# Conditional adapter, 16 batches: which queue issues the stores of the first result chunks

## The chip, the cores and the metric

The kernel runs on one core of one Trainium2 chip. The metric is the device time of one launch in microseconds (us). Everything is float32. All matrix products run on TensorE (PE), transposes and sums on VectorE (DVE), the ReLU on ScalarE (ACT). Transfers are issued by SyncE (SP) and by ACT, each on a DMA queue of its own: in the profile q1 is SP's and q10 is ACT's. Both queues are worked off by the same 16 DMA engines.

## The reference

The kernel computes an adapter whose two weight matrices are made anew for each of 16 batches from a condition vector of 128 numbers:

```
dWd = ((h @ Wdd.T + bdd) * 0.1).reshape(16, 128, 512)      # Wdd: 65536 x 128, 33.6 MB
dWu = ((h @ Wdu.T + bdu) * 0.1).reshape(16, 512, 128)      # Wdu: 65536 x 128, 33.6 MB
down = relu(einsum('bld,bnd->bln', x, Wd + dWd) + bd)      # x: 16 x 512 x 512, 16.8 MB
up   = einsum('bln,bdn->bld', down, Wu + dWu) + bu
result = x + up                                            # 16.8 MB
```

Wdd, Wdu and x are each read once and the result is written once, about 101 MB in all.

## The kernel before

**The data.** Wdd and Wdu are cut into 32 tiles each of 128 x 2048 numbers (1024 KB). Two tiles make a pair: 8 matmuls, which the trace shows as two records each, write 128 x 1024 numbers to `gen_ps`, DVE transposes them and writes the scaled sum with the base weights (`L299`, `L302`). x lies transposed in SBUF as four chunks of 128 columns (c = 0 to 3) by 16 batches, and the batches are handled in three groups of 6, 6 and 4. The result is written in place: `add_xs` (`L318`) adds product and bias onto x in `x_sb`, chunk by chunk, and counts `out_ready` up by one for each batch. Everything of one chunk is 4.19 MB; the store of a group of 6 batches is 1536 KB, of 4 batches 1024 KB.

**The order of the work.** PE first makes the down weights from Wdd (`gen_wdd`, `L183`), with the down products (`L203`) between. From then on it alternates, in an order written out by hand: `gen_wdu(m)` makes weights from Wdu tiles 2m and 2m + 1 (`L193`), and `ups(c, first, end)` computes the up products of chunk c for some batches (`L215`, one matmul, again two records, for each batch). Chunk c needs the weights of its own four pairs, `gen_wdu(4c)` to `gen_wdu(4c + 3)`. After `gen_wdu(13)` five batches are computed, after the others four or three; after `gen_wdu(15)` the last 3 batches of chunk 2 and the 16 of chunk 3 follow. DVE runs the same list.

**The ring.** Wdu tiles land in a ring of five buffers. SP issues the load of tile t (`L118`) when PE has used tile t - 5, so `load_wdu(31)` waits for the first tile of `gen_wdu(13)`, tile 26. After its last load SP goes on to its stores.

**The stores.** `store(eng, c, g, b, n)` (`L99` to `L104`) makes the engine `eng` wait until n batches of group g of chunk c are done and issues their store. The queues keep their program order: on ACT stand, behind the 16 ReLUs, the stores (0,0), (0,1), (0,2), (1,0), (2,1), (2,2), (3,0), (3,1), and group 2 of chunk 3 in two halves of 512 KB, and then the wait for all 13 stores. On SP stand (1,1), (1,2) and (2,0) behind the last Wdu load. The pairs are chunk and group.

Of the kernel before, what the change touches and what calls it, by code (L numbers as in the profile page):

```python
# [30 lines left out]
def build(nc, wdd, wdu, bases, small, x, out):  # L31
# [4 lines left out]
    with ExitStack() as ctx:  # L36
# [42 lines left out]
        def x_at(g, c, b, n):  # L79

            at = ((FIRST[g] * DCH) + c * GROUP[g] + b) * SEQ
            return x_sb[:, at:at + n * SEQ]
# [6 lines left out]
        def wdd_slot(k):  # L89
            at = SLOT_OF[k] * 4 * TILE  # L90
            return x_sb[:, at:at + 4 * TILE]
# [7 lines left out]
        def store(eng, c, g, b, n):  # L99
            eng.wait_ge(out_ready, c * BATCH + FIRST[g] + b + n)  # L100
            at = (c * BATCH + FIRST[g]) * P * SEQ
            here = out[at:at + GROUP[g] * P * SEQ].rearrange("(p b l) -> p b l", p=P, b=GROUP[g])
            eng.dma_start(here[:, b:b + n, :], x_at(g, c, b, n).rearrange("p (b l) -> p b l", b=n))\
                .then_inc(out_stored, 16)  # L104

        def loads_and_stores(sp):
            def load_x(g, c, n):

                at = (FIRST[g] * DCH + c * GROUP[g]) * SEQ * P
                size = n * GROUP[g] * SEQ  # L110
                sp.dma_start(x_sb[:, at // P:at // P + size],
                             x[at:at + P * size].rearrange("(p n) -> p n", p=P)).then_inc(x_loaded[g][c], 16)

            def load_wdu(t):
                if t >= RING:

                    sp.wait_ge(wdu_used, t - RING + 1)
                sp.dma_start(ring[:, t % RING, :], wdu[t]).then_inc(wdu_loaded[t % RING], 16)  # L118

            def load_wdd(k):  # L120

                at = k * 4 * TILE * P
                sp.dma_start(wdd_slot(k), wdd[at:at + 4 * TILE * P].rearrange("(p n) -> p n", p=P))\  # L123
                    .then_inc(wdd_loaded[SLOT_OF[k]], 16)

            def load_wdd_end(e):

                at = (PAIRS - 2 + e) * 2 * TILE * P
                sp.dma_start(ring[:, 2 * e:2 * e + 2, :], wdd[at:at + 2 * TILE * P]
                             .rearrange("(p t n) -> p t n", p=P, t=2)).then_inc(wdd_end_loaded[e], 16)  # L130

            sp.dma_start(raw[:, 0:2, :], bases[0]).then_inc(bases_loaded, 16)  # L132
            for k in range(SLOTS):
                load_wdd(k)
            for k in range(SLOTS, 6):

                sp.wait_ge(generated, 2 * (k - 3) + 2)
                load_wdd(k)
            load_x(0, 0, 2)
            sp.wait_ge(generated, 8)  # L140
            load_wdd(6)

            sp.wait_ge(generated, 10)
            load_x(0, 2, 1)
            load_wdd_end(0)
            load_wdd_end(1)
            load_x(0, 3, 1)
            sp.wait_ge(generated, 12)
            load_x(1, 0, 2)

            sp.wait_ge(generated, PAIRS - 1)
            load_wdu(0)
            load_wdu(1)
            load_x(1, 2, 2)
            sp.wait_ge(generated, PAIRS)
            load_wdu(2)
            load_wdu(3)
            load_x(2, 0, 2)
            load_wdu(4)
            load_wdu(5)  # L160
            load_x(2, 2, 2)
            for t in range(6, TILES):
                load_wdu(t)

            store(sp, 1, 1, 0, 6)
            store(sp, 1, 2, 0, 4)
            store(sp, 2, 0, 0, 6)
# [188 lines left out]
        def activations_and_stores(act):  # L356
            act.dma_start(small_sb[:, :], small).then_inc(small_loaded, 16)
            act.wait_ge(small_loaded, 16)

            act.wait_ge(generated, PAIRS - 1)  # L360
            act.dma_start(raw[:, 2:4, :], bases[1]).then_inc(up_bases_loaded, 16)
            def relu(b):
                act.wait_ge(down_done, b + 1)
                nc.scalar.activation(neck[:, b, :], main_ps[b % MAIN_BANKS][:, :], ACT.Relu, bias=bd_col)\  # L364
                    .then_inc(relu_done, 1)

            for b in range(BATCH):
                relu(b)
            store(act, 0, 0, 0, 6)
            store(act, 0, 1, 0, 6)  # L370
            store(act, 0, 2, 0, 4)
            store(act, 1, 0, 0, 6)
            store(act, 2, 1, 0, 6)
            store(act, 2, 2, 0, 4)
            store(act, 3, 0, 0, 6)
            store(act, 3, 1, 0, 6)
            store(act, 3, 2, 0, 2)
            store(act, 3, 2, 2, 2)
            act.wait_ge(out_stored, 16 * 13)

        loads_and_stores(nc.sync)
        products(nc.tensor)
        weights_and_sums(nc.vector)
        activations_and_stores(nc.scalar)


# [42 lines left out]
```

## Time and profile before

| | |
|---|---|
| median of 3 runs | 243.94 us (243.9 to 245.48) |
| the profiled execution, own time | 243.56 us |
| its span | 242.1 us |
| PE busy | 186.9 us (77%) |
| PE weight loads (PEld) | 62.0 us (26%) |
| DVE busy | 118.6 us (49%) |
| ACT busy | 12.3 us (5%) |
| DMA, mean over the span | 421 GB/s |
| q1 (SP), q10 (ACT) | 88.61 MB, 13.13 MB |

The span is what the profiler saw of the core from its first to its last event; the own time of the same execution is 1.46 us longer. Busy shares are of the span. The DMA digit of a slice is the mean busy share of the 16 DMA engines in tenths. The page gives the median time from issue to landing for each kind of transfer; a single transfer's is in the trace. Landing means that the transfer's semaphore has its last increment.

### The profile page before, as it was taken

Reading aid. Unit: us, or ns where it says so; the run is one execution under the profiler, and the core shown is the slowest. Engines: PE = TensorE matmul, PEld = TensorE weight load, DVE = VectorE, ACT = ScalarE, POOL = GpSimd, SP = SyncE. Lnnn points to the kernel's source line nnn. Section 1 sums busy time; section 2 is a strip of 40 time slices with the busy share of each in tenths; the row PEclk is TensorE's granted clock in tenths of the full one; section 3 lists DMA queues with packets and bytes.
Section 4 is the critical chain, followed back from the end, with each engine's and each line's share of the span. In section 5 each row is a group of like instructions: output and inputs, shape, how many; then the busy total and the mean of one; then the engine's idle time right before and its main releaser. Section 6 shows DMA issues by size and latency. Waiting matters only on the chain.

```text
span 242.1 us, 1839 instructions
## 1 busy us (share of the span) xinstructions
PE 186.9 (77%) x768; PEld 62.0 (26%) x768; DVE 118.6 (49%) x130; ACT 12.3 (5%) x17; POOL 0.2 (0%) x4
## 2 busy tenths in 40 slices
PE   0066644666469898669999999999857999999990
PEld 0011110101114232324343333333212332333440
DVE  1005626056270154310302133899764798989981
ACT  0000000000000002330042022000000000000000
POOL 0000000000000000000000000000000000000000
PEclk9999979659899999999999999999997999999999
DMA  8999999999999999999999999999999999999998
GB/s 312 439 428 433 433 433 430 428 433 433 430 414 420 425 430 438 432 397 457 391 432 436 410 425 416 422 418 434 430 425 422 424 427 420 425 429 422 425 398 348
DMA packets 9223, 101.84 MB, mean 421 GB/s; under 512 B 1152, under 2 KB 1152, under 8 KB 1664
## 3 DMA queue, kind: packets, MB, share of 16 engines
q1 hardware_dynamic: 7488, 88.61, 86.5%
q10 hardware_dynamic: 1728, 13.13, 12.9%
q8 instruction: 6, 0.10, 0.2%
q14 instruction: 1, 0.01, 0.0%
HBM read 84.95 MB, written 16.78 MB: 420 GB/s over the span
## 4 chain that ended last, share of the span: by engine, by line
DMA 48%; PE 47%; DVE 1%; SPq 1%; issue 0%
DMA x_sb<-x 24%; PE main_ps L215 18%; PE main_ps L203 16%; DMA x_sb<-wdd 13%; DMA ring<-wdu 11%; PE gen_ps L193 9%; PE gen_ps L183 5%; DVE turned L299 1%; SPq L123 0%; SPq L118 0%; DVE x_sb L318 0%; SPq L132 0%
## 5 line engine op out<-in xcount | busy, mean ns | idle before, releaser
L299 DVE STREAM_TRANSPOSE turned<-gen_ps 128x1024 f32<-128x1024 f32 x32 | 40.0, 1250 | 106.4 <-PE gen_ps L183 56.5
L183 PE MATMUL gen_ps<-x_sb,small_sb 128*32 128x512 f32 x224 | 37.0, 791 | 38.9 <-DMA x_sb<-wdd 26.5
L203 PE MATMUL main_ps<-x_sb,neck 128*128 128x512 f32 x128 | 57.3, 599 | 5.6 <-DMA x_sb<-x 5.5
L215 PE MATMUL main_ps<-neck,wu 128*128 128x512 f32 x128 | 59.4, 612 | 0.0
L318 DVE SCALAR_TENSOR_TENSOR x_sb<-main_ps,small_sb,x_sb 128x512 f32<-128x512 f32 x64 | 44.5, 745 | 1.6 <-PE main_ps L215 0.2
L193 PE MATMUL gen_ps<-ring,small_sb 128*32 128x512 f32 x256 | 31.8, 606 | 5.1 <-DMA ring<-wdu 5.1
L203 PEld LDWEIGHTS main_ps<-x_sb,neck 128*128 128x128 f32 x128 | 23.6, 190 | 39.6 <-issue 31.1
L215 PEld LDWEIGHTS main_ps<-neck,wu 128*128 128x128 f32 x128 | 23.8, 194 | 36.1 <-issue 30.1
L183 PEld LDWEIGHTS gen_ps<-x_sb,small_sb 128*32 128x32 f32 x224 | 7.3, 129 | 67.5 <-issue 42.0
L302 DVE SCALAR_TENSOR_TENSOR wu<-turned,base 128x512 f32<-128x512 f32 x16 | 16.9, 1054 | 0.6
L302 DVE SCALAR_TENSOR_TENSOR neck<-turned,base 128x512 f32<-128x512 f32 x16 | 16.8, 1051 | 0.5
L193 PEld LDWEIGHTS gen_ps<-ring,small_sb 128*32 128x32 f32 x256 | 6.4, 109 | 27.8 <-issue 20.8
L364 ACT ACTIVATE neck<-main_ps,small_sb 128x512 f32<-128x512 f32 x16 | 11.0, 688 | 46.0 <-PE main_ps L203 46.0
L286 DVE SCALAR_TENSOR_TENSOR base<-wu 128x512 f32<-128x512 f32 x2 | 1.4, 694 | 9.6 <-DMA wu<-bases 9.6
L364 ACT ACT_TABLE_LOAD x1 | 1.3, 1283 | 92.0 <-PE gen_ps L183 92.0
L183 PE MATMUL gen_ps<-ring,small_sb 128*32 128x512 f32 x32 | 3.8, 597 | 0.1
L183 PEld LDWEIGHTS gen_ps<-ring,small_sb 128*32 128x32 f32 x32 | 0.9, 109 | 2.8 <-issue 2.8
L418 POOL MEMSET const-bfloat16-1.0<- 128x1 bf16 x1 | 0.1, 102 | 0.0
L418 POOL MEMSET const-uint8-127<- 128x1 uint8 x1 | 0.1, 102 | 0.0
L418 POOL MEMSET const-float32-0.0<- 128x1 f32 x1 | 0.1, 99 | 0.2 <-issue 0.2
L418 POOL MEMSET const-float32-1.0<- 128x1 f32 x1 | 0.1, 99 | 0.0
## 6 DMA issues: line engine op xcount, KB each, us to landing
ring<-wdu SPq DMA_DIRECT2D x32, 1024.0 KB, 12.8
x_sb<-wdd SPq DMA_DIRECT2D x7, 4096.0 KB, 24.6
x_sb<-x SPq DMA_DIRECT2D x3, 3072.0 KB, 30.3
out<-x_sb ACTq DMA_DIRECT2D x6, 1536.0 KB, 10.1
ring<-wdd SPq DMA_DIRECT2D x2, 2048.0 KB, 31.3
x_sb<-x SPq DMA_DIRECT2D x2, 2048.0 KB, 26.0
x_sb<-x SPq DMA_DIRECT2D x2, 1536.0 KB, 31.1
out<-x_sb SPq DMA_DIRECT2D x2, 1536.0 KB, 14.3
```

The costliest lines, as they stand in the source:

```text
L183: last = nc.tensor.matmul(gen_ps[QUAD * j:QUAD * j + QUAD, h * BANK:h * BANK + BANK], cond_t, wdd_cols(p, h, j), start=True, stop=True)
L193: last = nc.tensor.matmul(gen_ps[QUAD * j:QUAD * j + QUAD, h * BANK:h * BANK + BANK], cond_t, ring[:, t % RING, j * BANK:(j + 1) * BANK], ...
L203: last = nc.tensor.matmul(main_ps[b % MAIN_BANKS][:, :], neck[:, b, k * NECK:(k + 1) * NECK], x_col(k, b), start=(k == 0), stop=(k == DCH ...
L215: nc.tensor.matmul(main_ps[(BATCH + u) % MAIN_BANKS][:, :], wu[:, c % 2, b, :], neck[:, b, :], start=True, stop=True).then_inc(up_done, 1)
L286: nc.vector.scalar_tensor_tensor(out=base[:, :], in0=raw[:, 2 * which + 1, :], scalar=DELTA_SCALE, in1=raw[:, 2 * which, :], op0=ALU.mult, ...
L299: nc.vector.transpose(turned[:, :], gen_ps[:, :]).then_inc(gen_turned, 1)
L302: nc.vector.scalar_tensor_tensor(out=dst, in0=delta, scalar=DELTA_SCALE, in1=base[:, col:col + 2 * PER].unsqueeze(1) .to_broadcast([P, BAT ...
L318: nc.vector.scalar_tensor_tensor(out=x_col(c, b), in0=main_ps[(BATCH + u) % MAIN_BANKS][:, :], scalar=small_sb[:, BU + c:BU + c + 1], in1= ...
L364: nc.scalar.activation(neck[:, b, :], main_ps[b % MAIN_BANKS][:, :], ACT.Relu, bias=bd_col)\
L418: nc = bacc.Bacc("TRN2", target_bir_lowering=False, num_devices=1, dynamic_dma_scratch_size=1024)
```

## The change

Four stores move from ACT's list to SP's, ahead of the three that already stand there: (0,0), (0,1), (0,2) and (1,0), 5632 KB in all. They are issued on q1 behind `load_wdu(31)`. The total number of stores, their sizes and what each waits for are as before, and so is the rest of ACT's list.

```diff
@@ -162,6 +162,10 @@
             for t in range(6, TILES):
                 load_wdu(t)
 
+            store(sp, 0, 0, 0, 6)
+            store(sp, 0, 1, 0, 6)
+            store(sp, 0, 2, 0, 4)
+            store(sp, 1, 0, 0, 6)
             store(sp, 1, 1, 0, 6)
             store(sp, 1, 2, 0, 4)
             store(sp, 2, 0, 0, 6)
@@ -366,10 +370,6 @@
 
             for b in range(BATCH):
                 relu(b)
-            store(act, 0, 0, 0, 6)
-            store(act, 0, 1, 0, 6)
-            store(act, 0, 2, 0, 4)
-            store(act, 1, 0, 0, 6)
             store(act, 2, 1, 0, 6)
             store(act, 2, 2, 0, 4)
             store(act, 3, 0, 0, 6)
```

## Rows read from the trace of the kernel before

**Rows 1.** Page: DMA busy in 40 slices; HBM traffic.
```profile
DMA  8999999999999999999999999999999999999998
...
HBM read 84.95 MB, written 16.78 MB: 420 GB/s over the span
```

**Rows 2.** Chain of waits (start us, us, what), one step in the Wdu stage.
```profile
167.07 16.04 DMA ring<-wdu
```

**Rows 3.** Stretches: busy us of each engine, clock granted, DMA share, GB/s.
```profile
145.00:160.00 15.00, 15.00 (x68) 5.16 (x59) 10.25 (x12) 1.38 (x2) 0.00 (x0) 1.00 1.01 418
161.10:216.50 55.40, 50.34 (x211) 16.62 (x204) 43.11 (x53) 0.00 (x0) 0.00 (x0) 0.97 1.01 426
180.00:190.00 10.00, 6.91 (x28) 2.37 (x28) 4.91 (x6) 0.00 (x0) 0.00 (x0) 0.83 1.01 424
230.00:236.00 6.00, 6.00 (x16) 2.58 (x14) 5.25 (x8) 0.00 (x0) 0.00 (x0) 1.00 0.94 397
```

**Rows 4.** Timeline, PE and DVE: start us, us, engine, line, operation.
```profile
160.46 1.92 PE L193 MATMUL gen_ps<-ring,small_sb 128*32 128x512 f32 x16
165.94 1.93 PE L193 MATMUL gen_ps<-ring,small_sb 128*32 128x512 f32 x16
...
206.26 1.92 PE L193 MATMUL gen_ps<-ring,small_sb 128*32 128x512 f32 x16
212.60 1.92 PE L193 MATMUL gen_ps<-ring,small_sb 128*32 128x512 f32 x16
218.09 1.92 PE L193 MATMUL gen_ps<-ring,small_sb 128*32 128x512 f32 x16
219.94 16.58 PE L215 MATMUL main_ps<-neck,wu 128*128 128x512 f32 x38
222.34 14.97 DVE L318 SCALAR_TENSOR_TENSOR x_sb<-main_ps,small_sb,x_sb 128x512 f32<-128x512 f32 x19
```

**Rows 5.** Loads of tiles 14, 15 and 31: issue instruction, then time to landing.
```profile
L118 SPq DMA_DIRECT2D ring<-wdu x1: 328/328/328, 151.5 to 151.5; - x1
DMA to landing us min/median/max: 9.6/9.6/9.6
L118 SPq DMA_DIRECT2D ring<-wdu x1: 327/327/327, 156.1 to 156.1; - x1
DMA to landing us min/median/max: 7.5/7.5/7.5
L118 SPq DMA_DIRECT2D ring<-wdu x1: 328/328/328, 207.4 to 207.4; - x1
DMA to landing us min/median/max: 9.1/9.1/9.1
```

**Rows 6.** Stores of result chunk 3, groups 0 and 1, read in the same way.
```profile
L103 ACTq DMA_DIRECT2D out<-x_sb x1: 338/338/338, 228.8 to 228.8; - x1
DMA to landing us min/median/max: 7.2/7.2/7.2
L103 ACTq DMA_DIRECT2D out<-x_sb x1: 339/339/339, 233.9 to 233.9; - x1
DMA to landing us min/median/max: 5.7/5.7/5.7
```

**Rows 7.** Issues by kind in the DMA view: KB each, us to landing.
```profile
wu<-bases SPq DMA_DIRECT2D x1, 512.0 KB, 3.4
```

**Rows 8.** First and third stores, and the DMA queues in 163.5 to 164.
```profile
160.66 77.02 ACTq L103 DMA_DIRECT2D out<-x_sb  x10
...
L103 ACTq DMA_DIRECT2D out<-x_sb x2: 338/338/339, 172.9 to 188.6; - x2
...
q10 hardware_dynamic: 9, 0.11, 52.4%
```

**Rows 9.** DMA queues in 165 to 170 us: packets, MB, share of 16 engines.
```profile
q10 hardware_dynamic: 102, 1.11, 51.9%
q1 hardware_dynamic: 138, 1.03, 48.8%
```

## The prediction

> **What bounds the kernel now.** The page first: the 16 DMA engines are at 9 tenths or more in all but the first and the last slice [rows 1], so the sum of the transfers sets the time, and an idle DMA engine anywhere is lost for good. The page also shows 16.78 MB written. Then the chain of waits: in the Wdu stage it passes through transfers, among them a load that is followed for 16.04 us [rows 2]. Then the stretches: DMA moves 418 GB/s while only loads run and 426 GB/s from 161.1 to 216.5 us, where four stores run beside them [rows 3]. In that second stretch PE is busy for 50.34 of 55.40 us, and from 180 to 190 its granted clock averages 0.83, so part of the 2.4 GHz level was lost to the 1.2 GHz level behind the waits. PE is held up there, but the DMA engines are not.
>
> PE's loss comes from the timeline [rows 4]. `gen_wdu(6)` and `gen_wdu(7)` start at 160.46 and 165.94 us, one period of 5.48 us apart. Undisturbed, `gen_wdu(13)` would start six periods later, at 165.94 + 6 x 5.48 = 198.8 us; it starts at 206.26. PE loses 7.5 us there, because the loads wait beside the stores: the four stores share the DMA engines about evenly with the loads (51.9% and 48.8% [rows 9]).
>
> **What the change moves.** ACT loses four issues, at 160.66 us, one between, at 172.9 and at 188.6 [rows 8]; they cost it 0.34 us each, and nothing of ACT's was waiting behind them but later stores. SP gets four issues of about 0.43 us behind the last load, 1.7 us, while that load is still on its way; it is behind 2.5 us of transfer, so this costs nothing; were the load already in, it would cost up to 0.4 us before the first store flows. Their waits are met before SP gets there: the last of the four was ready at 188.6 us even in the slow schedule. ACT's next store, (2,1), waits for batch 12 of chunk 2 and comes earlier with PE. The 5632 KB (5.77 MB) of the four stores no longer stand beside the loads but behind them.
>
> **Step 1, the loads run alone.** Tile 14 lands at 151.5 + 9.6 = 161.1 us and tile 15 at 156.1 + 7.5 = 163.6 [rows 5]: 2.5 us for 1.05 MB, the pace of the loads alone (418 GB/s [rows 3]). At this pace the 17 tiles 15 to 31 are in at 161.1 + 17 x 2.5 = 203.6 us, if none is issued too late. Before, tile 31 landed at 207.4 + 9.1 = 216.5.
>
> **Step 2, PE runs without a wait and now gates the loads.** PE uses two tiles in 5.48 us, the loads bring two in 5.0 us, so the lead of the issues over the queue melts by 0.5 us in each period. At tile 15 it is 161.1 - 156.1 = 5.0 us. Tile 31 is issued when PE is done with the first tile of `gen_wdu(13)`, at 198.8 + 1.1 = 199.9 us (before, 206.26 and 207.4 [rows 4, 5]). Tile 30 would land at 201.1, so the lead is then 1.2 us. No PE wait comes back: tile 31 is needed at `gen_wdu(15)`, which starts at 198.8 + (218.09 - 206.26) = 210.7 us.
>
> **Step 3, the price of a short lead.** Call H the lead below which the DMA engines run dry. The trace of before never has the load queue that empty, so H is bounded. From below: store (3,1) was issued at 233.9 us, (3,0) landed at 228.8 + 7.2 = 236.0 and (3,1) at 233.9 + 5.7 = 239.6 [rows 6]; a lead of 2.1 us and 3.6 us for 1.57 MB, the full pace, so 2.1 us is enough, and H may be less, down to nothing. From a cold queue: 512 KB landed 3.4 us after issue [rows 7], 1.25 us of it transfer at 420 GB/s, which leaves 2.15 us. From above: the first store, issued at 160.66, has its first packets after 163.5 [rows 8], some 3.0 us; with an estimated 0.9 us of the 2.15 for the way from the last packet to landing, that makes 3.9 us beside a full queue. I take 2.15 us, the row of the same queue that is closest to empty. Then tile 31 lands at 199.9 + 2.15 + 2.5 = 204.6 us, that is 1.0 us of DMA idle. With H = 0 it is 203.6, with 3.9 it is 206.3.
>
> The Trainium skill (DMA: Bandwidth & Descriptors, "Anatomy of one DMA — SWDGE (gpsimd) path") puts the fixed part of a DMA at about 2.0 us, most of it the receipt of the last write; by it tile 31 would land 0.15 us earlier than I say. That is a figure for another issuing path, and the 2.15 us that the cold load here leaves agree with it.
>
> **Step 4, all stores run behind the loads.** Before, 16.78 - 5.77 = 11.01 MB of stores took the 25.6 us from 216.5 us to the end, 430 GB/s. After, all 16.78 MB stand behind tile 31: 39.0 us. The queues don't run out: the last sums of DVE are done at 222.34 + 14.97 = 237.3 us before, 7.5 us earlier after, at 229.8, and the last transfers end 13 us later. The span ends at 204.6 + 39.0 = 243.6 us against 242.1, 1.5 us later. The gain of 7.5 us on PE is worth nothing, because at the end PE and DVE are done and the DMA engines are not. What is late next is the DMA backlog of the stores themselves.
>
> The two ends of the store pace: in the mixed stretch the 55.4 us held 17 loads (42.5 us at their own pace) and 5.77 MB of stores, which leaves 12.9 us for these, 447 GB/s; if stores always go so, 16.78 MB take 37.5 us. From the other side, from 230 to 236 us, with only ACT's queue busy, 397 GB/s [rows 3]; so 42.3 us. I take 430, from the longest stretch of stores alone.
>
> **The sum.** Against the profiled execution's own time: 243.56 + 1.5 = 245.1 us. Its own time stands 0.4 us below the median of 243.94; by the median it is 245.4. I say 245.2, between them, and give all times below in the same way, as 243.7 us and the difference of the spans. A difference of under 1% (2.4 us) can't be told from no change here, so "slower" begins at 246.4 us and "faster" below 241.5.
>
> **The rivals.**
>
> *A, the ring runs dry (slower).* H is 3.9 us, as for the first store beside a full queue. Leads under 3.9 us begin at tile 21, and every pair from then on waits for PE. The span ends at 206.3 + 39.0 = 245.3, 3.2 us later: 246.9 us. It decides from H above some 3.3 us, where 246.4 is passed. For it speaks the first store's 3.0 us; against it that this was a queue waiting beside a full one, and that a lead of 2.1 us sufficed at the end. Chance 0.12.
>
> *B, one queue of stores alone is slower than two (slower).* After the change SP's stores flow alone from 204.6 us until ACT's (2,1) at about 211.5, and ACT's last may be alone at the end. At 397 GB/s throughout, 204.6 + 42.3 = 246.9, 4.8 us later: 248.5 us. Against it: that stretch has a DMA share of 0.94, so the queue lacked work rather than pace. Chance 0.07. The Trainium skill (Perfetto Trace Analysis, "DMA Optimizations") advises one issuing engine for inputs and another for outputs, to let transfers spread; by that rule this change, which puts outputs behind inputs on SP, should lose, as B does. The trace agrees in so far as the mixed stretch moves 426 GB/s against 418.
>
> *C, PE's gain reaches the end (faster).* If the tail belonged to PE, the 7.5 us would come off: 236.2 us. The last slices of DMA, at 9, and the sum of bytes speak against it. From 161.1 us to the end 34.6 MB flow in 81.0 us, 427 GB/s; half of the gain would need 448 GB/s throughout. Chance 0.05.
>
> *D, stores always go at 447 GB/s (no change).* 204.6 + 37.5 = 242.1: 243.7 us. Chance 0.14.
>
> *E, the change doesn't do what it says.* If PE's waits had another cause than the stores, the last load would still be issued at 207.4 us, land at 212.1, and the 39.0 us of stores would end at 251.1, 9.0 us later: 252.7 us. The landing times of 7.5 us before the stores and 16 us beside them [rows 2, 5] speak against it. Chance 0.02.
>
> The forecast has the rest, 0.60: 244.2 us with H = 0 to 246.3 with H at 3.3.
>
> **The numbers.** The predicted time is the forecast's, 245.2 us. The range takes in the forecast, D and A: 243.2 to 247.4; B, C and E are left out. No change within 1%: 0.60 + 0.14 = 0.74. Slower: A, B and E, 0.21. Faster: C, 0.05.
>
> **What would show it.** In the profile after: seven stores of SP from about 200.3 us on, six of ACT; the last Wdu load issued at 199.9 us and landed at 204.6; no wait of PE for a Wdu tile behind 160 us, and no dip of the clock there; PE's last product at 236.5 - 7.5 = 229.0 us; DMA digits of 8 or 9 in the slices of 185 to 205 us with a rate below 418 GB/s; then some 430 GB/s to the end, and the last store's landing more than 10 us behind its issue. Wrong would be: a Wdu load issued far from 199.9 (step 2); a landing of tile 31 before 203.6 or behind 206.3 (step 3); stores at another pace than 430 GB/s (step 4); a last store that lands 5 us after its issue, for then the end would be PE's after all.

## The result, and the profile after

The changed kernel takes 249.4 us (median of 6 runs, 247.45 to 250.34), the kernel before 244.44 us beside it. The ratio is 1.0204, 95% interval 1.0174 to 1.0235: slower, clear of no change, by about 2%. The forecast was 245.2 us and no measurable change; the range ended at 247.4. The profiled execution has a span of 248.0 us and an own time of 249.43 us; the span before was 242.1.

The page after, slices of 6.2 us; the first line is the busy share of the DMA engines in tenths, the second what they moved:

```profile
DMA  6999999999999999999999999999999999999996
GB/s 257 465 465 423 423 423 423 420 423 439 425 473 388 429 423 422 427 443 408 436 410 444 407 419 423 418 420 394 404 375 369 402 303 408 422 430 433 426 429 259
...
HBM read 84.95 MB, written 16.78 MB: 410 GB/s over the span
```

The digits are the same as before [rows 1]: nine in every slice but the ends. Only the line below gives the loss away. From 167 us on the rate is 369 to 404 GB/s, in the slice at 200 us 303, and it is above 420 again from 211 on. So the busy share of the DMA engines can't be read as their pace.

The stretches after, with the columns of [rows 3]:

```profile
140.00:160.00 20.00, 20.00 (x87) 6.95 (x80) 12.14 (x13) 2.75 (x4) 0.00 (x0) 1.00 1.01 419
165.00:200.00 35.00, 35.00 (x156) 11.71 (x158) 31.63 (x41) 0.00 (x0) 0.00 (x0) 1.00 0.99 390
200.00:210.00 10.00, 10.00 (x44) 3.61 (x37) 8.66 (x11) 0.00 (x0) 0.00 (x0) 1.00 0.96 349
220.00:230.00 10.00, 9.46 (x23) 3.85 (x21) 8.75 (x12) 0.00 (x0) 0.00 (x0) 1.00 1.02 433
```

PE is busy throughout, at a granted clock of 1.00, its 2.4 GHz level, and no wait of PE for a Wdu tile is left. DMA moves 390 GB/s over 35 us, at a share of 0.99, where it moved 419 before 160 us.

The timeline after, in the form of [rows 4], with SP's and ACT's stores:

```profile
199.21 1.92 PE L197 MATMUL gen_ps<-ring,small_sb 128*32 128x512 f32 x16
212.89 16.57 PE L219 MATMUL main_ps<-neck,wu 128*128 128x512 f32 x38
...
215.25 15.00 DVE L322 SCALAR_TENSOR_TENSOR x_sb<-main_ps,small_sb,x_sb 128x512 f32<-128x512 f32 x19
...
200.71 5.69 SPq L103 DMA_DIRECT2D out<-x_sb  x7
...
211.87 18.75 ACTq L103 DMA_DIRECT2D out<-x_sb  x6
```

`gen_wdu(13)` starts at 199.2 us (before 206.26), PE's last product ends at 229.5 and DVE's last sum at 230.3, 7.1 us earlier than before. SP issues its seven stores from 200.7 us, ACT its six from 211.9. This is the schedule that the change was predicted to make, 0.4 us late from tile 15 on (issued at 156.5 us, before at 156.1).

The loads of tiles 30 and 31 after, read as [rows 5]:

```profile
L118 SPq DMA_DIRECT2D ring<-wdu x1: 328/328/328, 195.7 to 195.7; - x1
DMA to landing us min/median/max: 9.0/9.0/9.0
L118 SPq DMA_DIRECT2D ring<-wdu x1: 328/328/328, 200.3 to 200.3; - x1
DMA to landing us min/median/max: 8.4/8.4/8.4
```

Tile 30 lands at 195.7 + 9.0 = 204.7 us and tile 31 at 200.3 + 8.4 = 208.7. The forecast had 201.1 and 204.6. Behind tile 31 all 16.78 MB of stores take 39.3 us, where 39.0 were forecast. Both are counts from a landing to the end. What moved in these stretches is less, as the queues had begun on stores before tile 31 landed; the first line is of the kernel before, the second of the changed one:

```profile
216.50:242.10 25.60, 20.02 (x58) 7.90 (x56) 19.00 (x26) 0.00 (x0) 0.00 (x0) 0.99 0.95 400
208.70:248.00 39.30, 20.76 (x60) 8.30 (x58) 19.66 (x27) 0.00 (x0) 0.00 (x0) 0.81 0.95 401
```

The last store after:

```profile
L103 ACTq DMA_DIRECT2D out<-x_sb x1: 339/339/339, 230.3 to 230.3; - x1
DMA to landing us min/median/max: 17.7/17.7/17.7
```

It lands 17.7 us behind its issue, so at the end neither PE nor DVE counts: the chain of waits stops at DVE's last sum at 230.3 us, and what is left to 248 is transfers that had been issued already.

### The profile page after: what moved, and what is told of

It is laid out like the page before. It is cut to its first block, busy times and chain, and to the rows that moved or that the text cites. A ratio compares the mean times of both kernels' runs of the same rounds, so it can differ in the third digit from the quotient of the medians.

```text
span 248.0 us, 1839 instructions
## 1 busy us (share of the span) xinstructions
PE 186.2 (75%) x768; PEld 62.2 (25%) x768; DVE 117.9 (48%) x130; ACT 12.3 (5%) x17; POOL 0.2 (0%) x4
## 3 DMA queue, kind: packets, MB, share of 16 engines
HBM read 84.95 MB, written 16.78 MB: 410 GB/s over the span
## 4 chain that ended last, share of the span: by engine, by line
PE 53%; DMA 38%; DVE 1%; SPq 0%; issue 0%
PE main_ps L219 23%; DMA x_sb<-wdd 23%; DMA x_sb<-x 15%; PE main_ps L207 14%; PE gen_ps L197 12%; PE gen_ps L187 3%; DVE turned L303 1%; SPq L123 0%; DVE x_sb L322 0%; SPq L132 0%
## 5 line engine op out<-in xcount | busy, mean ns | idle before, releaser
L207 PE MATMUL main_ps<-x_sb,neck 128*128 128x512 f32 x128 | 59.0, 614 | 5.5 <-DMA x_sb<-x 3.1
L219 PE MATMUL main_ps<-neck,wu 128*128 128x512 f32 x128 | 58.1, 602 | 0.0
L207 PEld LDWEIGHTS main_ps<-x_sb,neck 128*128 128x128 f32 x128 | 24.2, 194 | 40.6 <-issue 33.7
L219 PEld LDWEIGHTS main_ps<-neck,wu 128*128 128x128 f32 x128 | 23.3, 190 | 35.0 <-issue 26.8
L197 PE MATMUL gen_ps<-ring,small_sb 128*32 128x512 f32 x256 | 30.8, 598 | 0.0
L187 PE MATMUL gen_ps<-ring,small_sb 128*32 128x512 f32 x32 | 3.8, 598 | 0.0
```

Source lines behind the costliest of these rows:

```text
L187: last = nc.tensor.matmul(gen_ps[QUAD * j:QUAD * j + QUAD, h * BANK:h * BANK + BANK], cond_t, wdd_cols(p, h, j), start=True, stop=True)
L197: last = nc.tensor.matmul(gen_ps[QUAD * j:QUAD * j + QUAD, h * BANK:h * BANK + BANK], cond_t, ring[:, t % RING, j * BANK:(j + 1) * BANK], ...
L207: last = nc.tensor.matmul(main_ps[b % MAIN_BANKS][:, :], neck[:, b, k * NECK:(k + 1) * NECK], x_col(k, b), start=(k == 0), stop=(k == DCH ...
L219: nc.tensor.matmul(main_ps[(BATCH + u) % MAIN_BANKS][:, :], wu[:, c % 2, b, :], neck[:, b, :], start=True, stop=True).then_inc(up_done, 1)
```

## The experiments

In all of them, the *lead* of a load is the time from its issue to the landing of the load ahead of it. A load counts as landed when the last of 16 increments of its semaphore has come. The second column of leads goes to the tenth increment of the load ahead instead; why is told below. Both are the least of tiles 15 to 31 in the profiled execution, and the DMA rate stands for two stretches. "Moved" are the MB of stores taken from beside the loads. Each ratio is to the kernel before, run beside it.

| kernel | moved | least lead, us | to the tenth increment, us | 165 to 200, GB/s | 200 to 210, GB/s | ratio, 95% |
|---|---|---|---|---|---|---|
| before | 0 | 5.0 | 2.9 | 426 | 423 | 1 |
| changed | 5.8 | 4.0 | 1.8 | 390 | 349 | 1.0204 (1.0174 to 1.0235) |
| ACT late | 5.8 | 1.7 | 1.5 | 400 | 403 | 1.0167 (1.0135 to 1.0199) |
| changed, PE faster | 5.8 | 6.1 | 4.7 | 421 | 428 | 1.0008 (0.9999 to 1.0017) |
| before, PE faster | 0 | 6.7 | 5.3 | 426 | 424 | 1.0003 (0.9985 to 1.002) |
| (1,0) moved | 1.6 | 3.4 | 2.0 | 425 | 398 | 1.0125 (1.0086 to 1.0164) |
| (0,2), (1,0) moved | 2.6 | 5.0 | 2.8 | 422 | 424 | 0.9988 (0.9962 to 1.0015) |
| (0,0), (0,1) moved | 3.1 | 2.5 | 1.7 | 400 | 426 | 1.009 (1.0056 to 1.0124) |
| (0,1), (0,2), (1,0) moved | 4.2 | 4.6 | 3.1 | 420 | 424 | 1.002 (0.9998 to 1.0041) |
| before, ring of 4 | 0 | 3.5 | 1.0 | 395 | 428 | 1.0235 (1.0175 to 1.0295) |
| changed, six stores held back | 5.8 | 3.4 | 1.5 | 386 | 348 | 1.0183 (1.0131 to 1.0235) |
| changed, loads in halves | 5.8 | 4.1 | 3.0 | 387 | 392 | 1.0194 (1.0141 to 1.0247) |

### The same loads without SP's stores

```diff
+            act.wait_ge(wdu_used, 27)
             store(act, 0, 0, 0, 6)
             store(act, 0, 1, 0, 6)
```
(on the kernel before)

> All stores are back on their queues of the kernel before, but ACT waits, ahead of the first one, until PE has used 27 Wdu tiles, the same event that releases the last Wdu load. So the loads run alone as in the changed kernel, and no burst of seven stores stands on SP's queue behind the last load. Theory 1 (loads that are issued with a lead of under some 4.5 us over their queue leave DMA engines short, whatever stands behind them): tiles 15 to 30 land at the pace of the changed kernel, about 2.8 us each from tile 19 on, tile 30 at 204 to 205 us, the span is 246.5 to 248.5 us and the ratio to the kernel before 1.015 to 1.025. Theory 2 (the loss comes from SP's seven stores in a row and from one queue carrying them): tile 30 lands at about 202, the span is 243 to 244.5 us, ratio 1.00 to 1.007.

It took 247.94 us, ratio 1.0167. The stretches of this kernel:

```profile
165.00:200.00 35.00, 35.00 (x159) 11.72 (x161) 31.63 (x40) 0.00 (x0) 0.00 (x0) 1.00 0.99 400
200.00:210.00 10.00, 10.00 (x45) 3.62 (x38) 8.67 (x11) 0.00 (x0) 0.00 (x0) 1.00 1.01 403
```

Of the 5.0 us of the changed kernel, 4.1 are there without one store moved to SP's queue. So theory 2 falls in the main. The landings held something that theory 1 had not foreseen. Tiles 15 to 26 land 2.5 us apart, at full pace, tile 30 at 201.8 us, not at 204 to 205, and still DMA moves only 400 GB/s. Tile 29:

```profile
L118 SPq DMA_DIRECT2D ring<-wdu x1: 328/328/328, 194.6 to 194.6; - x1
DMA to landing us min/median/max: 4.7/4.7/4.7
```

It was issued with a lead of 1.9 us and landed 4.7 us later. Less the 2.5 us of transfer that is 2.2 us, which is the H that I had taken. Measured by landings the price was right here, and measured by the bytes it was not. A landing is the last engine's. In the trace of the kernel before, the transfer's end packets, one of under 512 B for each of the 16 engines, stand so for tile 31 (DMA view of 214.1 to 214.6, 214.6 to 215.6 and 215.6 to 216.1 us):

```profile
DMA packets 34, 0.24 MB, mean 475 GB/s; under 512 B 10, under 2 KB 10, under 8 KB 10
DMA packets 40, 0.41 MB, mean 414 GB/s; under 512 B 1, under 2 KB 1, under 8 KB 1
DMA packets 26, 0.25 MB, mean 492 GB/s; under 512 B 5, under 2 KB 5, under 8 KB 5
```

Ten engines are done before 214.6 us, five only behind 215.6, 1.0 to 2.0 us later. The Trainium skill (DMA: Bandwidth & Descriptors, "Why a DMA increments its semaphore by 16 and not by 1") says that the engines of one DMA finish independently and that only the full 16 means that all has landed. The trace agrees, with these two groups. So most engines have 1 to 2 us less before them than the landing tells, and can run dry that much earlier.

The trace with ACT late shows them do it. These are the end packets of its tile 29 (198.5 to 199.1 us):

```profile
DMA packets 48, 0.26 MB, mean 437 GB/s; under 512 B 16, under 2 KB 16, under 8 KB 16
```

All 16 stand within 0.6 us. The 16 increments of tile 15 were spread over 1.8 us (162.0 to 163.8), those of tile 29 over 0.5 (198.9 to 199.4). The first increment came 36.9 us later, the last 35.6: the faster engines lost their head start while the slowest nearly kept its pace. On average over the 16, tile 29 is 1.7 us later than 14 tiles at full pace would be. That is 0.7 MB at 420 GB/s, what is missing at 400 GB/s over 35 us.

### PE faster, so that the loads have their lead

```diff
-                    nc.tensor.matmul(main_ps[...][:, :], wu[:, c % 2, b, :],
-                                     neck[:, b, :], start=True, stop=True)
+                    w = SEQ if c == 3 else SEQ // 2
+                    nc.tensor.matmul(main_ps[...][:, 0:w], wu[:, c % 2, b, :],
+                                     neck[:, b, 0:w], start=True, stop=True)
```
(on the changed kernel and, as control, on the kernel before; half of the up products of chunks 0 to 2 is left out, so neither gives the adapter's result)

> The changed kernel with the up products of chunks 0 to 2 made for 256 of 512 columns only; the rest of those products is left out, the additions and all transfers stay. PE then needs 3.7 us for a pair of Wdu tiles in place of 5.5, waits for the loads, and the load queue keeps a long lead. Theory 1 (short lead): the loads keep 2.5 us each, tile 31 lands at about 203.5 us although no store stands beside the loads, and the span is 203.5 + 39.3 = 243 us, 242 to 244, ratio 0.99 to 1.003. Theory 2 (SP's burst and one queue for the stores): tile 30 on time, tile 31 1.5 us late, stores as in the changed kernel, span 244 to 245.5. Theory 3 (loads alone and stores alone are slower than both mixed, whatever the lead): the loss stays, span 247 to 248 us.

> The control for the half-width up products: the kernel before with the same part left out. It is bound by the DMA engines and PE only gets more room, so all theories expect its time unchanged, span 241.5 to 242.5 us, ratio 0.993 to 1.002. If it is much faster, the comparison of the other one is with this and not with the kernel before.

The changed kernel with the faster PE took 244.09 us, ratio 1.0008, its control 243.87, ratio 1.0003. The two differ by 0.2 us, so without short leads the change costs some 0.1%. The changed one's stretches and its tile 31:

```profile
165.00:200.00 35.00, 28.37 (x175) 13.24 (x172) 34.76 (x45) 0.00 (x0) 0.00 (x0) 1.00 1.01 421
200.00:210.00 10.00, 6.11 (x33) 3.14 (x32) 9.93 (x13) 0.00 (x0) 0.00 (x0) 1.00 1.02 428
```

```profile
L118 SPq DMA_DIRECT2D ring<-wdu x1: 328/328/328, 193.8 to 193.8; - x1
DMA to landing us min/median/max: 9.8/9.8/9.8
```

All seven stores stand behind the loads on SP's queue as in the changed kernel, and tile 31 lands at 203.6 us, to the tenth what 17 x 2.5 us give. The rest of the change costs next to nothing while PE frees the ring early; the DMA rate is 421 GB/s with loads alone. Theory 3, unmixing, and theory 2 fall.

### One store moved

```diff
+            store(sp, 1, 0, 0, 6)
             store(sp, 1, 1, 0, 6)
...
-            store(act, 1, 0, 0, 6)
```
(on the kernel before)

> Only the store (1,0) moves to SP; (0,0), (0,1) and (0,2) stay on ACT, beside the loads. Theory 1 (short lead): 4.2 MB of stores still stand beside the loads, so that the load queue is some 10 us of transfer behind; the lead stays above 4.5 us, nothing is lost, ratio 0.997 to 1.003. Theory 2 (SP's burst behind the last load and one queue): four stores in a row in place of three, up to 0.5 us lost. Theory 3 (unmixing costs by the byte moved): 1.57 of 5.77 MB is moved, 0.27 of the loss of 5 us, 1.3 us, ratio 1.005.

It took 246.36 us, ratio 1.0125: worse than theory 1 had it, and than theory 3. The stretches:

```profile
190.00:200.00 10.00, 10.00 (x47) 3.55 (x40) 8.30 (x10) 0.00 (x0) 0.00 (x0) 1.00 1.01 420
200.00:210.00 10.00, 10.00 (x47) 3.26 (x46) 8.91 (x12) 0.00 (x0) 0.00 (x0) 1.00 1.00 398
210.00:220.00 10.00, 10.00 (x48) 3.22 (x47) 8.78 (x12) 0.00 (x0) 0.00 (x0) 1.00 1.00 380
```

The pace is full until 200 us and lost behind it, 398 and 380 GB/s. The lead was my error in the expectation. Tile 30 lands at 210.7 us and tile 31 is issued at 207.3, a lead of 3.4 us: PE had waited for tiles while (0,0), (0,1) and (0,2) stood beside the loads, each wait puts off every later issue, and (1,0) was no longer there to fill the queue again.

### Two stores moved

```diff
+            store(sp, 0, 2, 0, 4)
+            store(sp, 1, 0, 0, 6)
             store(sp, 1, 1, 0, 6)
...
-            store(act, 0, 2, 0, 4)
-            store(act, 1, 0, 0, 6)
```
(on the kernel before)

> (0,2) and (1,0) move to SP, 2.6 of the 5.8 MB; (0,0) and (0,1) stay on ACT. Theory 1: with one moved, the lead of tile 31 fell from 6.7 to 3.4 us and 2 us were lost; with two moved it falls to 2 us at tile 31 and short leads begin at tile 25 or so; ratio 1.012 to 1.02, between one moved (1.0125) and all four (1.020). A theory by which the loss is a fixed price of a fourth store on SP would give 1.0125 again.

It took 243.71 us, ratio 0.9988, no change. I had expected the loss to grow with what is moved, and it vanished. The stretches:

```profile
165.00:200.00 35.00, 32.48 (x143) 10.57 (x142) 28.70 (x36) 0.00 (x0) 0.00 (x0) 1.00 1.01 422
200.00:210.00 10.00, 10.00 (x47) 3.22 (x45) 9.07 (x12) 0.00 (x0) 0.00 (x0) 1.00 1.02 424
```

Tile 31 is issued at 203.1 us and tile 30 lands at 208.2: a lead of 5.1 us. This gave an account of the lead. Tile 31's lead is the forecast's 1.2 us without stores, plus the transfer time of the stores that stand beside the loads, less the delay of PE (the issue of tile 31 against 199.9 us):

| moved | stores beside, us | PE late, us | sum | measured lead |
|---|---|---|---|---|
| nothing | 13.6 | 7.5 | 7.3 | 6.7 |
| (1,0) | 9.9 | 7.4 | 3.7 | 3.4 |
| (0,2), (1,0) | 7.4 | 3.2 | 5.4 | 5.1 |
| (0,1), (0,2), (1,0) | 3.7 | 0.0 | 4.9 | 4.6 |
| (0,0), (0,1) | 6.2 | 3.2 | 4.2 | 6.6 |
| all four, ACT late | 0.0 | 0.2 | 1.0 | 1.7 |
| all four | 0.0 | 0.4 | 0.8 | 4.4 |

(3.7 us for a store of 1536 KB, 2.5 for one of 1024 KB.) The fourth line was run as its test. The account holds where tiles 15 to 30 come at full pace. In the last three lines they don't: bytes lost earlier make tile 30 late, and that lengthens the lead of tile 31 again.

### Three stores moved

```diff
-            store(sp, 0, 0, 0, 6)
             store(sp, 0, 1, 0, 6)
...
+            store(act, 0, 0, 0, 6)
             store(act, 2, 1, 0, 6)
```
(on the changed kernel)

> (0,1), (0,2) and (1,0) move to SP, 4.2 of the 5.8 MB; only (0,0) stays beside the loads. By the lead: the lead of the odd tiles falls by 0.5 us a pair from 5.0 at tile 15, as in the changed kernel, but the 3.7 us of (0,0) are added to it from tile 17 on, and PE hardly waits, so it is 6 to 8 us at tiles 19 to 25 and 4.5 to 5 at tile 31, at the edge. Ratio 1.000 to 1.006, so better than with only one store moved (1.0125). By any theory in which the loss grows with the bytes or the number of stores that are moved: between one moved and four moved, 1.0125 to 1.020.

It took 244.22 us, ratio 1.002 (0.9998 to 1.0041). Three stores moved cost less than one moved. The stretches:

```profile
165.00:200.00 35.00, 35.00 (x159) 11.65 (x161) 31.73 (x40) 0.00 (x0) 0.00 (x0) 1.00 1.01 420
200.00:210.00 10.00, 10.00 (x41) 3.67 (x34) 8.71 (x11) 0.00 (x0) 0.00 (x0) 1.00 1.02 424
```

Tile 31:

```profile
L118 SPq DMA_DIRECT2D ring<-wdu x1: 328/328/328, 199.9 to 199.9; - x1
DMA to landing us min/median/max: 7.0/7.0/7.0
```

Issued with a lead of 4.6 us, it lands 2.4 us behind tile 30, at 206.9. PE is busy for 35.00 of 35 us here as in the changed kernel, and DMA moves 420 GB/s against 390. So it isn't PE's full activity that slows the DMA engines either.

### The first two stores moved

```diff
-            store(sp, 0, 2, 0, 4)
-            store(sp, 1, 0, 0, 6)
...
+            store(act, 0, 2, 0, 4)
+            store(act, 1, 0, 0, 6)
             store(act, 2, 1, 0, 6)
```
(on the changed kernel)

> (0,0) and (0,1) move to SP, 3.1 of the 5.8 MB; (0,2) and (1,0) stay on ACT. The same number of stores is moved as in the run that moved (0,2) and (1,0) and lost nothing. By the lead: until (0,2) starts at about 176 us the loads run as in the changed kernel, with leads of 4.0 to 4.3 at tiles 19 and 21 and the first losses there (170 to 180 us: 400 to 412 GB/s); then (0,2) and (1,0) give back 2.5 and 3.7 us of lead, and the rest runs at full pace. Loss 0.5 to 1.5 us, ratio 1.001 to 1.007. By the bytes: the same as the other pair within 0.1%, ratio 0.999.

It took 245.43 us, ratio 1.009. By the number of stores or the bytes it should have done as well as the other pair. Two of its stretches:

```profile
170.00:180.00 10.00, 10.00 (x48) 3.34 (x46) 9.41 (x12) 0.00 (x0) 0.00 (x0) 1.00 0.94 343
190.00:200.00 10.00, 8.67 (x44) 2.81 (x37) 7.37 (x10) 0.00 (x0) 0.00 (x0) 1.00 1.01 428
```

The loss stands where the lead is short, and the pace is full again once (0,2) and (1,0) are beside the loads. It is larger than expected, 343 GB/s against 400 to 412. In this execution PE came into the stage later, with a lead of 3.3 us at tile 15 where the others had 5.0, and of 2.5 at tile 19. How much of the ratio is owed to that the run doesn't tell; this execution took 246.67 us, 1.2 above the median.

This execution is also evidence of another kind. Up to 165 us this kernel runs the same instructions as the changed one, and no store has been issued. The same holds for the run below that holds six stores back, whose profiled execution also has PE late, with a lead of 3.4 us at tile 15. Here is 155 to 165 us in both, where the changed kernel, with its 5.0 us at tile 15, moves 419 GB/s:

```profile
155.00:165.00 10.00, 10.00 (x47) 3.27 (x46) 8.94 (x12) 0.00 (x0) 0.00 (x0) 1.00 0.98 392
155.00:165.00 10.00, 10.00 (x47) 3.25 (x46) 8.89 (x12) 0.00 (x0) 0.00 (x0) 1.00 0.95 388
```

PE's start is what differs, and with it the lead, and the rate falls by 27 to 31 GB/s.

### A shorter ring, stores untouched

```diff
-RING = 5
+RING = 4
```
(on the kernel before)

> The kernel before, stores where they were, with a ring of 4 Wdu buffers in place of 5, so that every Wdu load is issued one tile (2.5 us) later. Theory 1 (a short lead slows the loads, whoever stands behind them): between 140 and 160 us, where no store has been issued yet, the lead of the odd tiles is 2.5 to 3 us in place of 5, and DMA moves 385 to 405 GB/s there in place of 419; behind it, PE waits more and the whole is 3 to 8 us slower. Theory 2 (stores on SP's queue are the cause): 419 GB/s in 140 to 160 us.

It took 250.28 us, ratio 1.0235 (1.0175 to 1.0295). Before any store is issued:

```profile
140.00:160.00 20.00, 20.00 (x83) 6.90 (x80) 12.42 (x14) 2.75 (x4) 0.00 (x0) 1.00 0.99 397
```

397 GB/s against 419 in the kernel before [rows 3: 418 from 145 to 160]. The price of a short lead needs no store beside the loads or behind them. The rate is as theory 1 had it, the leads are not: with four buffers the even tiles have the short ones, 4.1 us at tile 8 and 3.5 at tile 10 in place of 2.5 to 3, and then tiles 10 and 11 land 0.8 and 1.5 us late, which lengthens the lead again.

### What holds tile 31 up

```diff
             store(sp, 0, 0, 0, 6)
+            sp.wait_ge(wdu_loaded[(TILES - 1) % RING], 16 * ((TILES - 1) // RING + 1))
             store(sp, 0, 1, 0, 6)
```
(on the changed kernel)

> The changed kernel with SP waiting, between its first store and the other six, until Wdu tile 31 has landed. One store of 3.7 us stands behind tile 31 instead of seven. Theory 1 (only the lead counts): tile 31 takes 4 us behind tile 30 as in the changed kernel, the time stays 247.5 to 250 us, ratio 1.015 to 1.025. Theory 2 (six more stores issued in a row while the queue is nearly dry hold the last load up): tile 31 takes 2.8 us or less, the time is 1.2 us better or more, ratio 1.008 to 1.015.

It took 249.25 us, ratio 1.0183 (1.0131 to 1.0235). Tile 31:

```profile
L118 SPq DMA_DIRECT2D ring<-wdu x1: 328/328/328, 201.6 to 201.6; - x1
DMA to landing us min/median/max: 9.0/9.0/9.0
```

It lands at 210.6 us, 4.5 us behind tile 30 (206.1), with one store behind it. So the six further stores on SP's queue are not what holds it up. The time of this run doesn't decide as much, since the held-back stores leave the queues short themselves (353 GB/s from 205 to 210 us, against 423 in the changed kernel). With a lead of 5.1 or 7.4 us it took 2.4 us whatever stood behind.

### Twice as many loads of half the size

```diff
-                sp.dma_start(ring[:, t % RING, :], wdu[t]).then_inc(wdu_loaded[t % RING], 16)
+                for h in range(2):
+                    half = slice(h * TILE // 2, (h + 1) * TILE // 2)
+                    sp.dma_start(ring[:, t % RING, half], wdu[t][:, half]).then_inc(...)
```
(on the changed kernel; PE waits for 32 in place of 16)

> The changed kernel with each Wdu tile loaded by two transfers of 512 KB. The lead in us stays as it was, the number of transfers doubles. If each transfer pays a price at its start when the lead is short (theory 1a), the loss against 418 GB/s from 165 to 200 us, which was 25 GB/s, grows to about 50, and the time to 251 to 254 us. If only the gap in time counts (theory 1b), it stays at 20 to 30 GB/s and the time at 248 to 250.5 us; the stretch from 140 to 160 us, with a long lead, shows in both what the split itself costs.

It took 248.97 us, ratio 1.0194 (1.0141 to 1.0247).

```profile
140.00:160.00 20.00, 20.00 (x87) 7.00 (x80) 12.39 (x13) 2.75 (x4) 0.00 (x0) 1.00 1.03 409
165.00:200.00 35.00, 35.00 (x159) 11.70 (x161) 31.75 (x40) 0.00 (x0) 0.00 (x0) 1.00 1.01 387
```

The split costs 10 GB/s by itself (409 against 419). The short lead costs 22 GB/s on top, where it cost 29 in the changed kernel. Doubling the transfers doesn't double the loss, so it is no price for each transfer. But the halves lose bytes with 3.0 us left to the tenth increment, where whole tiles lose none; that isn't explained.

## Why the prediction was wrong

The mechanism that sets the end was right, and one price in it was not.

**What bounds the kernel**: held. The DMA engines set the end, and PE's 7.1 us came to nothing.

**The moved issues** cost nothing: held. SP waits for none of the four.

**Step 1, 2.5 us for a tile**: held for the pace itself, as the run with the faster PE shows (203.6 us). The changed kernel didn't reach it.

**Step 2, the lead melts by 0.5 us a pair, issue of tile 31 at 199.9 us**: held but for 0.4 us (200.3), by which tile 15 was late already. The lead at tile 31, forecast as 1.2 us, was 4.4, because tile 30 was late itself. The run with ACT late shows the melting undisturbed: leads of 5.0, 4.6, 4.1, 3.5, 3.0, 2.6, 2.0, 1.9 and 1.7 us for tiles 15, 17 and so on to 31.

**Step 3, H = 2.15 us, 3.9 at most**: failed, and with it the sum. Tile 31 landed at 208.7 us and not at 204.6. Of the 4.1 us, 0.4 are PE's and 3.7 the price of the short lead, beyond the 1.0 us that the forecast gave it. The forecast put all of that idle time at tile 31. In fact bytes were lost from tile 19 on, whose lead was 4.0 us, and tile 30 was 3.6 us late (204.7 against 201.1). The rows that I took H from, the stores (3,0) and (3,1) [rows 6] and the cold load [rows 7], give what the slowest engine needs. The faster ones are dry 1 to 2 us before it.

The trace of before held the warning. From 230 to 236 us, around the very store with the lead of 2.1 us, it shows 397 GB/s and a share of 0.94 [rows 3]. I used that row for rival B, as a queue that lacked work, and didn't see that it was H's own row. I also let the bounds end at 3.9, and used H as a gap in landings where it is bytes that the engines don't move. The 0.9 us in that bound, for the way from the last packet to landing, stood in no row: tile 31 before has its last end packets from 215.6 to 216.1 us and lands at 216.5, some 0.5 us.

**What H is.** The landing follows one engine, and it can be far behind the others. In the changed kernel 15 of the 16 increments of tile 22 are there at 181.6 us and the last at 184.3. Counted to the tenth increment of the load ahead, the loss goes by the lead. "Lost" is what a tile's average increment comes later than 2.5 us behind that of the tile ahead:

| kernel, tile | lead to the landing, us | to the tenth increment, us | lost, us |
|---|---|---|---|
| changed, 17 | 4.5 | 2.9 | 0.0 |
| changed, 23 | 6.0 | 1.8 | 0.4 |
| changed, 27 | 5.2 | 1.8 | 0.7 |
| ACT late, 19 | 4.1 | 2.5 | 0.0 |
| ACT late, 27 | 2.0 | 1.7 | 0.5 |
| ACT late, 28 | 4.0 | 3.9 | 0.0 |

So it is in all the traces but the one with loads in halves, for tiles 8 to 31 with no store beside them. All 24 loads with less than 2.45 us to the tenth increment lost 0.07 to 0.65 us; of the 145 with more, 141 lost less than 0.1, and none over 0.22. By the landing no line can be drawn: loads with 5 and 6 us lost bytes, and others with 4.0 lost none. Here H is about 2.5 us to the tenth increment, which makes over 4 us to the landing, as the last engine is usually 1.5 us behind the tenth.

**Step 4, 39.0 us of stores at 430 GB/s**: held as a count from tile 31's landing to the end, 39.3. The 430 GB/s is no rate that the engines had over that stretch (400 before, 401 after); the same start on the stores ahead of the landing is in both.

**The rivals.** A came nearest as a mechanism, a queue that runs dry: its time of 246.9 us was too low because its H was. B's 248.5 us was nearer to the 249.4 measured, and that is luck. Its cause, one queue slower than two, falls with the run with the faster PE (428 GB/s from 200 us, with SP's stores). In the same way the change lost, as the rule beside B would have it, but not for where the outputs were issued: with ACT late they stayed on ACT and 4.1 us were lost all the same. C did not come about. D did not either: the stores' best stretch moved 433 GB/s. E did not: the change does what it says.

**The signs.** The issue near 199.9, the missing waits and dip of PE, the last product, the late landing of the last store and the pace from 211 us to the last slice were as listed; the landing of tile 31 "behind 206.3" was the sign for a wrong step 3, and came.

**What stays open.** Why one engine falls behind by 2 us more in a single tile (tile 22 of the changed kernel lands 4.3 us behind tile 21), which the run with ACT late doesn't show. Once it has, the landings overstate the lead of the others: tile 31 of the changed kernel had 4.4 us by the landing and 2.2 to the tenth increment, and with the stores held back 4.5 and 1.7. That fits their landing 4.0 and 4.5 us behind tile 30. No run changed the spread of the engines on purpose; that the faster ones run dry is read from increments and bytes that fit each other. What a lost byte costs at the end is not worked out for each run either. The loss depends on the lead, whether stores, PE or the ring shorten it, but the lead by the landing alone doesn't order it (390 GB/s at a least lead of 4.0 us, 400 at 1.7).

No version beat the kernel before. Two stores moved equals it, and frees PE 4 us earlier, but the bytes are the same and the DMA engines were full already.

## What to carry to other kernels

A load that is issued when a buffer comes free needs a lead over its queue that covers the faster DMA engines, and other traffic beside the loads can be what keeps that lead: taking it away speeds up the consumer and starves the transfer engines, in a kernel that is bound by them. To forecast it, take the landing of the load ahead less the issue, add the transfer time of what stands beside, and subtract what the consumer waits. For loads of 1 MB, 2.5 us to the tenth increment were enough here, or 4.6 us to the landing. Read GB/s and not the busy share to see whether DMA is at its pace.

## What the hardware showed that was not expected

The DMA engines of the changed kernel show a busy share of 1.01 at 419 GB/s and of 0.99 at 390: the share hides a loss of 7%. It shows in how long the packets took. From 165 to 200 us 65 of 1665 packets of 8 KB took over 0.5 us, up to 2.0, where 2 of 764 did from 145 to 160 and the usual one takes 0.31; what they took beyond that adds up to 2.3 of each engine's 35 us. The 16 engines end one 1 MB load in two groups, ten within 0.5 us and five 1.0 to 2.0 us later, and with short leads the groups close up. And the loss is not ordered by what is moved: 1.6 MB cost 1.25%, 4.2 MB 0.2%.
